# Masking the compressed-attention logits in two steps on two engines instead of one predicated copy

## The chip, the cores and the metric

One core of one Trainium2 chip. The time is the device time of one launch in microseconds; the median of three runs of the kernel before is 1636.28 us (1635.4 to 1638.8). Engines: PE is TensorE, with PEld for its weight loads; DVE is VectorE, ACT ScalarE, POOL GpSimd, SP the engine that issues the DMAs.

## The reference, cut to what matters

A transformer layer on x of 8 x 512 x 256: attention of 16 heads of 16 dimensions in three branches (keys compressed to 32 blocks of 16 tokens, the tokens of the 4 best blocks, a local window) and, beside it, a feed-forward part with a gated MLP and a product-key mixture of 1024 small experts. The change touches the logits of the compressed branch:

```python
s_b = jnp.einsum('bhtd,bhnd->bhtn', q, k_c) / scale
c_ok = pos[:, None] >= blk_end[None, :]
logits_c = jnp.where(c_ok, s_b, NEG)
out_c = jnp.einsum('bhtn,bhnd->bhtd', jax.nn.softmax(logits_c, axis=-1), v_c)
_, top_idx = jax.lax.top_k(logits_c, r_eff)
```

NEG is -1e9. A block counts for a token only if it ends at or before it; the best four of the masked logits choose the blocks of the second branch.

## The kernel before, in words

A first stage projects queries, keys and values and stores them; a last one applies the output projection. Between them lies the long middle stage with 32 steps. A step t handles one unit of attention (one batch entry, four heads: P x TT x HG x NB = 128 x 4 x 4 x 32 logits) and 128 tokens of the feed-forward part. Each engine has its own program for a step, written out by hand in the order in which it runs; between engines only semaphores order the work. `need(eng, name, t)` waits until the named result of step t is done, `done(name, ins)` reports it. The program of step t already does the front part of unit n = t + 1: its compressed logits, the choice of its blocks, the maxima of its scores and its expert candidates. The last step (`tail`) has no n; a `lead` ahead of the loop does the front part of unit 0.

PSUM is used in rings of banks. Q has two banks and the jobs `lc` (compressed logits), then for each head h the jobs `ph3`, `ph0`, `ph1` (scores of all keys, for the maxima per block), then `m0`, `m1`. TensorE fills a job's bank once the job two places before it was read (`wait_free`, `released`). F has two banks for `w0, w1, sim, g0, u0, g1, u1, t0, t1`, the products of the feed-forward part.

What happens around the masking in one step:

- TensorE computes `lc` of unit n (`compressed`, line 1657 the matmul), then the key scores `sim`, blocks of the MLP (`up_rows`, line 1546), and between them the scores of queries and keys (`queries`, 1564).
- VectorE, after four passes over the experts' weights (`expert`, 1423), copies the logits from PSUM to `lc` where `block_ok` is 1 (`compressed`, 1335); elsewhere `lc` keeps the NOT_YET that a memset wrote once. Then `best_blocks` takes the eight largest of each token and head (1345, 16 instructions), and `selection` strikes out the four best (`match_replace`, 1359) in two halves: eight of them before `gate(t, 0)` (1310), eight after the three `block_max` of head 0 (1326). `up` (1317) multiplies the MLP's halves.
- GpSimd waits for the maxima (`top_done`), runs a tiny `pad_wait` (1058) and copies `strike` (1063), which VectorE's `match_replace` waits for; it then subtracts the maximum (`pc`, 1066) and adds up the four heads of expert weights in `weights` (1116), head after head as ScalarE's `share` (1200) of each is done. `candidates` (1087, 1088, 1092) and `silu_weights` (1122) follow.
- ScalarE's second `share(t, 1)` comes after `key_scores(n)`; `weights` of head 1 waits for it (`ms_done`, two counts).

`pad_wait` is an operation on one column that keeps an engine from reading what its own previous operation is still writing.

Of the kernel before, what the change touches and what calls it, by code (L numbers as in the profile page):

```python
# [21 lines left out]
ALU = mybir.AluOpType  # L22
# [5 lines left out]
NB = T // BLK  # L28
WIN = 32
P = 128  # L30
TT = T // P
HG = 4
# [9 lines left out]
NOT_YET = -1.0e9  # L42
LOWEST = -3.0e38
# [109 lines left out]
def build(nc, x, Wq, Wk, Wv, Wo, Wck, Wcv, Wg, bg, Fg, fbg, Fu, fbu, Fd, fbd, Rq, keys, down, up, out):  # L153
# [16 lines left out]
    with outer:  # L170
# [21 lines left out]
        block_ok = sb("block_ok", [P, TT, NB])  # L192
        block_no = sb("block_no", [P, TT, NB])
# [226 lines left out]
        with inner:  # L420
# [54 lines left out]
            constants = sem("constants_t")  # L475
# [365 lines left out]
        with inner:  # L841
# [12 lines left out]
            lc = sb("lc", [P, TT, HG, NB + 4])  # L854
            top = sb("top", [P, TT, HG, 8])
            strike = sb("strike", [P, TT, HG, 8])
# [8 lines left out]
            bmax = sb("bmax", [P, TT, HG, NB])  # L865
# [51 lines left out]
            Q = ring("q", 2, q_jobs, front=q_jobs)  # L917
# [7 lines left out]
            N_NEAR, N_PARTS, N_LATE = 3, 12, 4  # L925
            S = {}
            for name, per, ahead in (
                    ("top_done", 1, 0), ("strike_done", 1, 0),
                    ("pc_in", 1, 0), ("pc_exp", 1, 0), ("cfac_done", 1, 0), ("pc_done", 1, 0),
                    ("smax_done", 1, 0), ("shift_lo", 1, 0), ("shift_done", 1, 0), ("shift_top", 1, 0),  # L930
                    ("xb_done", 1, 0), ("at_sum", 1, 0), ("at_done", 1, 1),
                    ("th_done", 2, 0), ("t8_done", 1, 0), ("xy_in", 1, 0), ("xy_done", 1, 0), ("cand_done", 1, 0),
                    ("c8_done", 1, 0), ("e8_in", 1, 0), ("e8_exp", 1, 0), ("nmax_done", 1, 0), ("sum_done", PH, 0),
                    ("ex_done", PH, 0), ("mw_done", PH, 0), ("ms_done", PH, 0), ("cw_sum", PH - 1, 0), ("csm_done", 1, 0), ("crec_done", 1, 0), ("clast_sum", 1, 0), ("clast_done", 1, 0),
                    ("cw_done", 1, 1), ("tw_done", 2, 0), ("st_at", 16, 1), ("st_y", 16, 1)):
                S[name] = Signal(sem(name), per, ahead=bool(ahead))
# [6 lines left out]
            def need(eng, name, t, n=None):  # L943
                eng.wait_ge(S[name].sem, S[name].at(t, n))
# [4 lines left out]
            def done(name, ins):  # L949
                ins.then_inc(S[name].sem, 1)  # L950
# [87 lines left out]
            def _(pool):  # L1038
# [5 lines left out]
                for r in (Q, K, F, Y):  # L1044
                    for s in r.free:
                        pool.sem_inc(s, 1)
                for m, val in ((lc[:, :, :, 0:NB], NOT_YET), (lc[:, :, :, NB:NB + 4], LOWEST), (strike[:, :, :, 4:8], LOWEST), (bmax[:, :, :, :], 0.0),
                               (shift_l[:, :, :, 2:NB], 0.0), (pto[:, :, :, :], 0.0), (pad[:, 0:4], 0.0),
                               (four[:, :], float(PH))):
                    g_.memset(m, val).then_inc(constants, 1)  # L1050
                pool.sem_inc(armed, 1)
                pool.wait_ge(constants, 8)

                pool.wait_ge(units_in, 16 * 6)

                def pad_wait():

                    g_.tensor_tensor(pad[:, 2:3], pad[:, 3:4], pad[:, 3:4], ALU.add)  # L1058

                def selection(t, now=None):  # L1060
                    need(pool, "top_done", t)
                    pad_wait()
                    done("strike_done", g_.tensor_copy(strike[:, :, :, 0:4], top[:, :, :, 0:4]))
                    if now:
                        K.wait_full(pool, now, "pcT")
                    done("pc_in", g_.tensor_tensor(pc[:, :, :, :], lc[:, :, :, 0:NB],
                                                   top[:, :, :, 0:1].broadcast_to([P, TT, HG, NB]), ALU.subtract))
# [42 lines left out]
                def weights(t, heads):  # L1110

                    for h in heads:
                        need(pool, "ms_done", t, h + 1)
                        if h > 1:
                            need(pool, "cw_sum", t, h - 1)
                        done("cw_sum", g_.tensor_tensor(cw[:, :], mw[:, 0, :] if h == 1 else cw[:, :], mw[:, h, :], ALU.add))  # L1116
# [23 lines left out]
                def lead(n):  # L1140
                    g_.tensor_copy(ko[SP3:P, :, :, :].rearrange("p a h t -> p (a h) t"),
                                   onehot[SP3:P, None, :].broadcast_to([P - SP3, 2 * HG, T])).then_inc(key_blocks, 1)
                    pool.wait_ge(key_blocks, 1)
                    selection(n)
                    candidates(n)

                    block_shares(n)
                    shifts(n)

                def step(t):  # L1150
                    n = None if t.tail else t.next()
                    if n:
                        selection(n, now=t)
                    weights(t, (1, 2, 3))
                    last_expert(t)
                    if n:
                        candidates(n, now=t)
                        result_in(t)
                        block_shares(n)
                        shifts(n)  # L1160
                    else:
                        silu_weights(t)
                        result_in(t)
                    branches(t)
# [3 lines left out]
            def _(act):  # L1168
                s = nc.scalar
                act.wait_ge(armed, 1)  # L1170
                act.wait_ge(constants, 8)

                def head(t, h):

# [121 lines left out]
            def _(dve):  # L1296
                v = nc.vector
                dve.wait_ge(armed, 1)
                dve.wait_ge(constants, 8)
                cn = Chain(dve, near_chain, 9)  # L1300
                cf = Chain(dve, far_chain, 4)

                def pad_wait(own):

                    v.memset(pad[:, own:own + 1], 0.0)
# [25 lines left out]
                def compressed(t):  # L1331

                    Q.wait_full(dve, t, "lc")
                    pad_wait(10)
                    Q.released("lc", v.copy_predicated(
                        lc[:, :, :, 0:NB], block_ok[:, :, None, :].bitcast(mybir.dt.uint32).broadcast_to([P, TT, HG, NB]),
                        Q.bank("lc")[:, :].rearrange("p (i h n) -> p i h n", i=TT, h=HG)))

                def best_blocks(t):

                    Q.wait_read(dve, t, "lc")
                    pad_wait(0)
                    for i in range(TT):
                        for h in range(HG):
                            last = v.max(top[:, i, h, :], lc[:, i, h, 0:NB])  # L1345
                    done("top_done", last)
# [183 lines left out]
            def _(pe):  # L1530
                mm, tr = nc.tensor.matmul, nc.tensor.transpose
                pe.wait_ge(armed, 1)
                pe.wait_ge(units_in, 16 * 6)
                pe.wait_ge(constants, 8)

                def up_rows(t, name, j, k):

# [115 lines left out]
                def compressed(t):  # L1653
                    Q.wait_free(pe, t, "lc")
                    loaded_by(pe, near_in, N_NEAR, t)
                    for i in range(TT):
                        last = mm(Q.bank("lc")[:, P * i:P * i + P], qf[:, t.half, P * i:P * i + P], kc[:, t.half, :],
                                  start=True, stop=True)
                    Q.filled("lc", last)
# [253 lines left out]
```

## Time and profile before

| | |
|---|---|
| median of three runs | 1636.28 us |
| the profiled execution: its own time, its span | 1636.28 us, 1634.6 us |
| TensorE busy | 1516.4 us (93%), mean granted clock 0.965 |
| VectorE busy | 1171.2 us (72%) |
| ScalarE busy | 982.9 us (60%) |
| GpSimd busy | 935.3 us (57%) |
| DMA | 105.09 MB, mean 64 GB/s |

How to read it: a share is of the whole span. The first stage takes about the first 240 us, the last the final 60. In the page's picture of 40 slices TensorE is busy in at least nine tenths of every slice of the middle stage, VectorE in about eight tenths, GpSimd and ScalarE in about six. A matmul's end is modelled, so matmuls overlap in the rows, and a TensorE that is busy need not be at its peak. In the timelines, what stands in brackets is the idle time of the engine ahead of the row and what ended it. The rows that matter stand below.

### The profile page before, as it was taken

The page shows a single profiled execution, that of the slowest core. Times are in us where ns is not written, and L with a number is a line of the kernel's source. Part 1 is how long each engine was busy: PE and PEld are TensorE (multiplying, and loading weights), DVE is VectorE, ACT ScalarE, POOL GpSimd, SP SyncE. Part 2 cuts the span into 40 slices and gives each one's busy share as a digit, 9 for nine tenths or more (in the row PEclk, how much of TensorE's full clock was granted, in tenths as well). Part 3 has the DMA queues.
Part 4 walks back from the last instruction along what each step waited for, and adds up shares of the span by engine and source line. Part 5 has one row for each costly group of instructions (what it writes and reads, how often), then busy time and mean ns, then how long its engine had stood idle before and what let it go on. Part 6 is the DMA issues. An engine that isn't in the chain of part 4 may idle for free. (4 is left out here: it accounts for less than half of the span.)

```text
span 1634.6 us, 42009 instructions
## 1 busy us (share of the span) xinstructions
PE 1516.4 (93%) x14000; PEld 1112.1 (68%) x14096; DVE 1171.2 (72%) x4571; ACT 982.9 (60%) x1784; POOL 935.3 (57%) x855
## 2 busy tenths in 40 slices
PE   3888767999999999999999999999999999999958
PEld 3555554777777777777777777777777777777647
DVE  3444418788888888888888888888888888888612
ACT  0656634666666666666666666666666666666621
POOL 5434434666666666666666666666666666666610
PEclk8888987999999999999999999999999999999989
DMA  6354441111111111111111111111111111111035
GB/s 206 126 186 152 156 153 50 42 41 41 40 40 40 40 40 40 40 40 40 40 40 40 40 40 40 40 40 40 40 40 40 40 40 40 40 41 42 8 120 196
DMA packets 151611, 105.09 MB, mean 64 GB/s; under 512 B 63336, under 2 KB 145688, under 8 KB 151576
## 3 DMA queue, kind: packets, MB, share of 16 engines
q1 hardware_dynamic: 143128, 96.27, 19.5%
q10 hardware_dynamic: 8448, 8.39, 1.6%
q8 instruction: 18, 0.29, 0.1%
q14 instruction: 17, 0.14, 0.0%
HBM read 64.45 MB, written 40.16 MB: 64 GB/s over the span
## 5 line engine op out<-in xcount | busy, mean ns | idle before, releaser
L1092 POOL TENSOR_TENSOR sumxy<-xy 128x1024 f32<-128x1024 f32 x128 | 241.1, 1907 | 0.0
L1326 DVE TENSOR_REDUCE bmax<-q_bank 128x32 f32<-128x512 f32 (+3 forms) x512 | 220.4, 482 | 9.9 <-PE q_bank L1564 7.7
L1179 ACT ACTIVATE pts<-k_bank 128x512 f32<-128x512 f32 (+2 forms) x384 | 177.7, 491 | 50.1 <-PE k_bank L1600 45.6
L1423 DVE SCALAR_TENSOR_TENSOR mw<-sumxy,c,ex 128x1024 f32<-128x1024 f32 x128 | 176.2, 1397 | 5.5 <-ACT ex L1194 3.0
L1116 POOL TENSOR_TENSOR cw<-cw,mw 128x1024 f32<-128x1024 f32 x64 | 150.4, 2350 | 45.1 <-ACT mw L1200 42.6
L1546 PE MATMUL f_bank<-xt,wfg 128*128 128x128 f32 x1024 | 159.7, 284 | 1.8
L1546 PE MATMUL f_bank<-xt,wfu 128*128 128x128 f32 x1024 | 158.7, 277 | 0.0
L1564 PE MATMUL q_bank<-ko,qo 96*128 96x512 bf16 (+3 forms) x512 | 142.3, 305 | 12.4 <-DVE bmax L1326 10.4
L1546 PEld LDWEIGHTS f_bank<-xt,wfu 128*128 128x128 f32 x1024 | 144.5, 191 | 10.0
L1546 PEld LDWEIGHTS f_bank<-xt,wfg 128*128 128x128 f32 x1024 | 140.1, 192 | 10.3
L1194 ACT ACTIVATE ex<-sumxy,nmax 128x1024 f32<-128x1024 f32 x128 | 142.9, 1141 | 6.0 <-DVE mw L1423 3.1
L1200 ACT ACTIVATE mw<-mw,erec 128x1024 f32<-128x1024 f32 x128 | 145.9, 1140 | 0.0
L1058 POOL TENSOR_TENSOR pad<-pad 128x1 f32<-128x1 f32 x32 | 6.2, 194 | 239.9 <-DVE top L1345 239.9
L1717 PE MATMUL y_bank<-wfd,hT 128*128 128x256 f32 x512 | 138.9, 394 | 1.8
L1731 PE MATMUL y_bank<-wup,cwT 128*128 128x256 f32 x512 | 124.4, 386 | 0.0
L1554 PE MATMUL f_bank<-wdn,xt 128*128 128x512 f32 x256 | 121.4, 597 | 0.0
L1600 PE MATMUL k_bank<-qo,ko 128*128 128x384 bf16 (+3 forms) x480 | 120.2, 293 | 0.0
L1350 DVE TENSOR_REDUCE lmax<-q_bank 128x8 f32<-128x512 f32 x64 | 43.5, 691 | 99.8 <-PE q_bank L1586 99.8
L1186 ACT ACTIVATE ptl<-k_bank 128x512 f32<-128x512 f32 x128 | 76.4, 597 | 64.1 <-remote 52.9
L1210 ACT ACTIVATE sw<-f_bank 128x512 f32<-128x512 f32 x64 | 37.9, 592 | 119.7 <-PE f_bank L1554 119.1
L1717 PEld LDWEIGHTS y_bank<-wfd,hT 128*128 128x128 f32 x512 | 89.5, 190 | 22.2 <-DVE hT L1317 9.6
L1239 ACT ACTIVATE qo<-k_bank 32x512 bf16<-32x512 f32 x128 | 75.4, 589 | 43.9 <-PE k_bank L1707 38.7
(233 smaller groups left out, 3637.9 us busy)
## 6 DMA issues: line engine op xcount, KB each, us to landing
qo<-s_qs SPq DMA_DIRECT2D x192, 64.0 KB, 2.2
ko<-s_ks SPq DMA_DIRECT2D x192, 64.0 KB, 2.3
s_qs<-parts SPq DMA_DIRECT2D x8, 768.0 KB, 3.6
s_ks<-parts SPq DMA_DIRECT2D x8, 768.0 KB, 5.6
s_v<-vo SPq DMA_DIRECT2D x8, 544.0 KB, 3.0
vv<-s_v SPq DMA_DIRECT2D x32, 136.0 KB, 2.3
xin<-in_L_attn_x_dram SPq DMA_DIRECT2D x8, 512.0 KB, 6.7
s_xt<-xT SPq DMA_DIRECT2D x8, 512.0 KB, 6.6
```

Source lines behind the costliest of these rows:

```text
L1092: done("sum_done", g_.tensor_tensor(sumxy[:, h, :, :], xy[:, 0, h, 0:XK, None].broadcast_to([P, XK, KEYS]), xy[:, 1, h, None, :].broadcast ...
L1116: done("cw_sum", g_.tensor_tensor(cw[:, :], mw[:, 0, :] if h == 1 else cw[:, :], mw[:, h, :], ALU.add))
L1179: last = s.activation(pts[:, h, OFFS[j]:OFFS[j] + n], bank[:, 0:n], ACT.Exp)
L1194: done("ex_done", s.activation(ex[:, h % 2, :], sumxy[:, h, :, :].rearrange("p a b -> p (a b)"), ACT.Exp, bias=nmax[:, h:h + 1]))
L1200: done("ms_done", s.activation(mw[:, h, :], mw[:, h, :], ACT.Copy, scale=erec[:, h:h + 1], accum_out=csm[:, h:h + 1]))
L1326: last = v.tensor_reduce(bmax[:, i, h, 0:n], Q.bank(job)[:, o:o + n * BLK].rearrange("p (n j) -> p n j", j=BLK), AX.X, ALU.max)
L1423: done("mw_done", v.scalar_tensor_tensor(mw[:, h, :], sumxy[:, h, :, :].rearrange("p a b -> p (a b)"), c8[:, h, 7:8], ex[:, h % 2, :], ALU ...
L1546: last = mm(dst, w_[:, c, o:o + P], xt[:, t.half, c, :], start=False, stop=(c == 1), skip_group_check=True)
L1554: last = mm(F.bank(job)[:, :], xt[:, t.half, c, :], w_[:, c, o:o + 512], start=(c == 0), stop=(c == 1))
L1564: last = mm(bank[:, o:o + n], qo[0:SP3, t.half, h, P * i:P * i + P], ko[0:SP3, t.half, h, 0:n], start=True, stop=(i > 0))
L1717: mm(Y.bank("y")[:, 0:C], hT[:, f, :], wfd[:, f, :], start=(f == 0), stop=False)
L1731: last = mm(Y.bank("y")[:, 0:C], cwT[:, e, :], wup[:, e, :], start=False, stop=(e == 7))
```

## The change

The predicated copy goes. VectorE multiplies the logits by `block_ok` (1 or 0) on their way from PSUM to `lc`, and GpSimd adds `block_no` (0 where the block counts, NOT_YET elsewhere) in place. A new signal `lc_done` reports the addition; VectorE's maxima wait for it, where before they waited for their own engine's copy. VectorE's `pad_wait` ahead of the copy goes too, and so does the memset of `lc` with NOT_YET ahead of the loop. In GpSimd's step the first of the three weight additions moves ahead of the masking and of `selection`. `block_no` and `block_ok` existed before and are made in the first stage as before.

```diff
             for name, per, ahead in (
-                    ("top_done", 1, 0), ("strike_done", 1, 0),
+                    ("lc_done", 1, 0), ("top_done", 1, 0), ("strike_done", 1, 0),
...
-                for m, val in ((lc[:, :, :, 0:NB], NOT_YET), (lc[:, :, :, NB:NB + 4], LOWEST), (strike[:, :, :, 4:8], LOWEST), (bmax[:, :, :, :], 0.0),
+                for m, val in ((lc[:, :, :, NB:NB + 4], LOWEST), (strike[:, :, :, 4:8], LOWEST), (bmax[:, :, :, :], 0.0),
...
-                pool.wait_ge(constants, 8)
+                pool.wait_ge(constants, 7)
...
+                def compressed(t):
+                    Q.wait_read(pool, t, "lc")
+                    done("lc_done", g_.tensor_tensor(lc[:, :, :, 0:NB], lc[:, :, :, 0:NB],
+                                                     block_no[:, :, None, :].broadcast_to([P, TT, HG, NB]), ALU.add))
...
                     pool.wait_ge(key_blocks, 1)
+                    compressed(n)
                     selection(n)
                     candidates(n)
...
                 def step(t):
                     n = None if t.tail else t.next()
-                    if n:
+                    weights(t, (1,))
+                    if n:
+                        compressed(n)
                         selection(n, now=t)
-                    weights(t, (1, 2, 3))
+                    weights(t, (2, 3))
                     last_expert(t)
...
                 def compressed(t):
 
                     Q.wait_full(dve, t, "lc")
-                    pad_wait(10)
-                    Q.released("lc", v.copy_predicated(
-                        lc[:, :, :, 0:NB], block_ok[:, :, None, :].bitcast(mybir.dt.uint32).broadcast_to([P, TT, HG, NB]),
-                        Q.bank("lc")[:, :].rearrange("p (i h n) -> p i h n", i=TT, h=HG)))
+                    Q.released("lc", v.tensor_tensor(
+                        lc[:, :, :, 0:NB], Q.bank("lc")[:, :].rearrange("p (i h n) -> p i h n", i=TT, h=HG),
+                        block_ok[:, :, None, :].broadcast_to([P, TT, HG, NB]), ALU.mult))
 
                 def best_blocks(t):
 
-                    Q.wait_read(dve, t, "lc")
+                    need(dve, "lc_done", t)
                     pad_wait(0)
```

How the order changes on GpSimd, at the head of a step. `cw<-mw` is the first weight addition (head 1), `cw<-cw,mw` the next; rows named ISA are waits on semaphores. Before:

```order
L1058 TENSOR_TENSOR pad<-pad 128x1
L1063 COPY strike<-top 128x16x4
L132 ISA
L1066 TENSOR_TENSOR pc<-lc,top 128x512
L944 ISA
L1116 TENSOR_TENSOR cw<-mw 128x1024
```

With the change:

```order
L1121 TENSOR_TENSOR cw<-mw 128x1024
L136 ISA
L1062 TENSOR_TENSOR lc<-lc,block_no 128x16x32
L944 ISA
L1058 TENSOR_TENSOR pad<-pad 128x1
L1068 COPY strike<-top 128x16x4
L132 ISA
L1071 TENSOR_TENSOR pc<-lc,top 128x512
```

The addition of the first weights went from behind `pc` to the front, and the masking of `lc` stands between it and the strike.

On VectorE, from the last expert pass of a step (`mw`) to the first reductions (`bmax`). Before:

```order
L1423 SCALAR_TENSOR_TENSOR mw<-sumxy,c,ex 128x1024
L132 ISA
L1305 MEMSET pad 128x1
L1335 COPY_PREDICATED lc<-block_ok,q_bank 128x16x32
L136 REGISTER_ALU
L1305 MEMSET pad 128x1
L1345 MAX top<-lc 128x8 x16
L944 ISA
L1305 MEMSET pad 128x1
L1359 MATCH_REPLACE struck<-strike,lc 128x36 x8
L1310 SCALAR_TENSOR_TENSOR hT<-hT,f_bank 128x512
```

With the change:

```order
L1430 SCALAR_TENSOR_TENSOR mw<-sumxy,c,ex 128x1024
L132 ISA
L1342 TENSOR_TENSOR lc<-q_bank,block_ok 128x16x32
L944 ISA
L1313 MEMSET pad 128x1
L1352 MAX top<-lc 128x8 x16
L1313 MEMSET pad 128x1
L1366 MATCH_REPLACE struck<-strike,lc 128x36 x8
L1318 SCALAR_TENSOR_TENSOR hT<-hT,f_bank 128x512
```

The order of the other instructions is the same; between the product and the maxima now stands a wait (L944) for another engine.

## Rows read from the trace of the kernel before

**Rows 1.** The middle of the span by windows: TensorE, its loads, VectorE, ScalarE, GpSimd, clock.
```profile
400.00:1500.00 1100.00, 1093.75 (x11005) 801.20 (x11086) 894.97 (x3588) 719.35 (x1374) 701.16 (x621) 1.00 0.14 41
```

**Rows 2.** Waits from 400 to 1500 us: total, times, longest one.
```profile
PEld y_bank L1717 <- DVE hT L1317: 8.4, 27, 0.3
PEld q_bank L1564 <- DVE bmax L1326: 6.8, 27, 0.3
...
DVE bmax L1326 <- PE q_bank L1564: 5.7, 27, 0.2
...
POOL pad L1058 <- DVE top L1345: 205.4, 27, 8.2
```

**Rows 3.** The line of VectorE's predicated copy: shortest, median, longest in ns.
```profile
L1335 DVE COPY_PREDICATED lc<-block_ok,q_bank x32: 721/724/728, 245.0 to 1502.3; 128x512 f32<-128x512 uint32 x32
```

**Rows 4.** VectorE's timeline in one step: start, duration, what it is.
```profile
808.16 0.72 DVE L1335 COPY_PREDICATED lc<-block_ok,q_bank 128x512 f32<-128x512 uint32 x1
...
809.04 1.48 DVE L1345 MAX8 top<-lc 128x8 f32<-128x32 f32 x15
811.00 0.09 DVE L1359 MATCH_VALUE_LOAD struck<-strike,lc 128x8 f32 x1 [0.49 <-issue]
...
813.00 0.69 DVE L1310 SCALAR_TENSOR_TENSOR hT<-hT,f_bank 128x512 f32<-128x512 f32 x1 [0.59 <-ACT hT L1210]
813.61 0.68 DVE L1326 TENSOR_REDUCE bmax<-q_bank 128x32 f32<-128x512 f32 x1
...
817.05 0.69 DVE L1317 TENSOR_TENSOR hT<-hT,f_bank 128x512 f32<-128x512 f32 x1
...
818.69 1.67 DVE L1326 TENSOR_REDUCE bmax<-q_bank 128x32 f32<-128x512 f32 x4
...
827.23 0.06 DVE L1305 MEMSET pad<- 128x1 f32 x1 [2.25 <-POOL cand L1088]
```

**Rows 5.** ScalarE's timeline in the same step.
```profile
809.21 0.19 ACT L1200 ACTIVATION_READ_ACCUMULATOR mw<-mw,erec 128x1 f32 x1
```

**Rows 6.** GpSimd's timeline in the same step.
```profile
810.60 0.19 POOL L1058 TENSOR_TENSOR pad<-pad 128x1 f32<-128x1 f32 x1 [7.03 <-DVE top L1345]
...
810.91 1.07 POOL L1066 TENSOR_TENSOR pc<-lc,top 128x512 f32<-128x512 f32 x1
811.95 2.36 POOL L1116 TENSOR_TENSOR cw<-mw 128x1024 f32<-128x1024 f32 x1
...
825.25 1.27 POOL L1087 TENSOR_TENSOR xy<-xy,sim 128x512 f32<-128x512 f32 x1
826.47 0.63 POOL L1088 TENSOR_TENSOR cand<-t 128x256 f32<-128x256 f32 x1
...
838.21 1.38 POOL L1075 TENSOR_TENSOR pc<-pc,cfac 128x512 f32<-128x512 f32 x1
```

**Rows 7.** TensorE's timeline in the same step, matmuls, then a weight load.
```profile
814.41 0.61 PE L1546 MATMUL f_bank<-xt,wfu 128*128 128x128 f32 x4
814.86 0.27 PE L1564 MATMUL q_bank<-ko,qo 96*128 96x256 bf16 x1
...
816.07 0.60 PE L1546 MATMUL f_bank<-xt,wfu 128*128 128x128 f32 x4
...
819.41 0.10 PEld L1564 LDWEIGHTS q_bank<-ko,qo 96*128 96x128 bf16 x1 [0.25 <-DVE bmax L1326]
```

**Rows 8.** TensorE's timeline and windows in the projecting stage.
```profile
76.14 5.47 PE L799 MATMUL tbank<-kP,wck 128*128 128x128 f32 x32 [3.60 <-ACT kP L606]
...
77.30:80.60 3.30, 3.30 (x17) 3.30 (x17) 1.92 (x8) 3.25 (x4) 2.20 (x3) 0.50 0.00 0
...
218.70:223.30 4.60, 4.60 (x40) 4.40 (x40) 0.76 (x2) 2.77 (x4) 4.60 (x5) 1.00 0.36 126
...
218.66 3.81 PE L799 MATMUL tbank<-kP,wck 128*128 128x128 f32 x32 [1.54 <-ACT kP L606]
...
227.23 4.99 PE L799 MATMUL tbank<-vT,wcv 128*128 128x128 f32 x28 [3.89 <-ACT vT L627]
```

More of the change, by code:

```diff
@@ L1170, in _ @@
                 act.wait_ge(armed, 1)
-                act.wait_ge(constants, 8)
+                act.wait_ge(constants, 7)
                 def head(t, h):
@@ L1298, in _ @@
                 dve.wait_ge(armed, 1)
-                dve.wait_ge(constants, 8)
+                dve.wait_ge(constants, 7)
                 cn = Chain(dve, near_chain, 9)
@@ L1533, in _ @@
                 pe.wait_ge(units_in, 16 * 6)
-                pe.wait_ge(constants, 8)
+                pe.wait_ge(constants, 7)
                 def up_rows(t, name, j, k):
```

## Prediction, made before the changed kernel was run

> **What bounds the kernel now.** I read the engines' busy time over the long middle first, then the waits there, and then one step in the timelines of four engines. Between 400 and 1500 us TensorE is busy 1093.75 of 1100.00 us at a granted clock of 1.00; VectorE has 894.97 and GpSimd 701.16 [rows 1]. So the span is TensorE's instruction stream, and another engine costs time only where TensorE waits for it. Two such waits stand in every step, and both are short: 6.8 us in 27 steps for `bmax` (0.25 us each) and 8.4 us for `hT` (0.31) [rows 2]. They say that VectorE is just behind TensorE in this stretch, so what delays VectorE there goes straight to the end.
>
> The 32 records of the predicated copy, from 245.0 to 1502.3 us, give the step: 1257.3/31 = 40.56 us [rows 3]. The first stands in the lead, ahead of the loop, the other 31 in steps 0 to 30; the last step has none. I work through the step that begins at 800 us; the waits of rows 2 have the same length in all 27 steps of their window, so one step stands for all.
>
> **The chain before.** VectorE copies at 808.16 (0.72 us), runs its 16 maxima to 810.52, and can start `match_replace` at 811.00, 0.40 us after GpSimd's pad at 810.60 [rows 4, 6]. Its eight end at 812.41, the gate starts at 813.00 after 0.59 us for ScalarE's tanh, and the first reduction of head 0 runs from 813.61 to 814.29 [rows 4]. That one frees the bank which TensorE wants next, at 814.86, with no wait [rows 7]: 0.53 us of slack. In the 0.59 and the 0.53 lies all the room that there is.
>
> **The change part by part.**
>
> *Copy into multiply, and the pad dropped.* A VectorE operation that reads PSUM and SBUF at 128x512 f32 takes 0.69 us (`hT`, 817.05) against the copy's 0.72 [rows 4]. The multiply ends at about 808.85, and 0.04 us is gained per step. The rows hold no multiply of exactly this access pattern, so 0.67 to 0.75 is its range. The memset for the end of the pipeline ran beside the copy: nothing. The removed memset of `lc` and seven constants for eight lie ahead of the loop, at nothing.
>
> *The wait that is added.* The maxima now wait for GpSimd's addition. In GpSimd's queue `weights(t, (1,))` stands ahead of the addition and wants ScalarE's second `share`. ScalarE's record of that ends at 809.21 + 0.19 = 809.40 [rows 5]. A signal between engines takes 0.13 us (`cand` ends at 827.10, VectorE starts at 827.23) [rows 4, 6]. So GpSimd starts at 809.53 and not at 808.9, when the product is there. The weights' addition is 2.36 us [rows 6] and ends at 811.89. Before, it ran behind the strike, where nothing of VectorE waited for it; now it is in the chain.
>
> *The addition itself.* No row has it. GpSimd's operations on 512 elements took 1.27 us (`xy`, two full operands), 1.07 and 1.38 us (`pc`, one operand repeated) [rows 6]. The broadcast of `block_no` is over heads, its innermost 32 numbers are read in full, so `xy` is nearest: 1.27, from 1.05 to 1.40. It ends at 813.16, and VectorE starts its maxima at 813.29. The Trainium skill (GPSIMD Engine Reference, 3.1) counts about 2.6 cycles per element for a GpSimd operation of two inputs. By that this would be an estimate of some 1.1 us, and the forecast would be about 5 us lower; the trace's 1.27 us is somewhat above it.
>
> *Behind it.* What is queued on VectorE behind the waiting maxima: the matches, the gate, all reductions of the step. Maxima 810.52 - 808.88 = 1.64 us, to 814.93. GpSimd's pad 0.08 later, 0.40 to the matches, 1.41 for eight of them: 816.82. The gate and the first reduction are then on this chain: 0.61 and 0.68 us, to 818.11 [rows 4]. TensorE gets the bank 0.04 later (819.37 to 819.41) [rows 4, 7], so its matmul of 814.86 moves to 818.15: a gap of 3.29 us. After that VectorE needs 818.69 - 813.61 = 5.08 us to the first reduction of head 1, less 0.21 us of a wait that no longer arises [rows 2, 4]: it starts at 822.30, and TensorE's load of 819.41 moves to 823.02, by 3.61 us. From there both run on in the old distance, and the rest of the step (GpSimd's candidates, the banks, the next loads) shifts with them. GpSimd has slack: its own longest wait, 205.4 us in 27 steps [rows 2], takes the 1.27 us of new work. The two remaining weight additions come after the strike as before and are early enough: VectorE's `csum` follows its own shifted stream.
>
> Sum of this part: 3.6 us x 31 steps = 112 us. In the lead the addition and its two signals, 1.27 + 2 x 0.13 = 1.5 us, are on VectorE's opening chain. Together 113 us. With the addition at 1.05 or 1.40 it is 106 or 117.
>
> *TensorE's clock.* The gap is new: in the steady part TensorE stood at 1.00 throughout [rows 1]. What does a gap of 3.3 us do? In the projecting stage 32 matmuls of line 799 took 3.81 us after a gap of 1.54 us, at 1.00. After a gap of 3.60 us the same 32 took 5.47 us, with 0.50 in the records from 77.30 to 80.60. After one of 3.89 us 28 of that line took 4.99 us [rows 8]. So a fall to 1.2 GHz costs 5.47 - 3.81 = 1.66 us, and 3.29 us lies much nearer to the gaps with a fall than to the one without. I take a fall in four steps of five, and 1.5 us for it on average, since part of the low stretch may lie in the gap itself. With the full 1.66, TensorE is 3.29 + 1.66 = 4.95 us late. Its two short waits then vanish, and VectorE waits for the rows of `u` instead: these end at 816.07 + 0.60 = 816.67 [rows 7], would end at 821.62 and reach VectorE at about 821.70, where its multiply stood at 817.05 [rows 4]. So a step costs 4.65 us with the full fall, 4.5 with my average one, 3.6 without. The mean is 0.8 x 4.5 + 0.2 x 3.6 = 4.3 us, and 31 x 4.3 + 1.5 = 135 us.
>
> The Trainium skill (TensorE: Matmul & The Clock Gate, What's actually happening) has half clock as the default, released by activity. By that rule a dense kernel can be slowed by a wait in more than the wait; the two gaps above agree, and a kernel that keeps TensorE waiting for less would owe only the 113 us.
>
> The profiled execution took 1636.28 us, which is the median of the three runs too, 1.7 us over its span of 1634.6. So 1636.3 + 135 = 1771 us.
>
> **Rivals.** *The clock holds.* Speaks for it: a gap of 1.54 us did not bring it down, TensorE is dense on either side, and no gap of just 3.3 us is in my rows. Then the cost is the chain alone: 1636.3 + 113 = 1749 us.
>
> *The clock falls and stays low for longer.* With every step at 1.2 GHz twice as long, a step costs another 1.66 us, 31 x 6.3 + 1.5 = 197 us: 1833 us; in half the steps about 1800. Against it: from 77.30 to 80.60 it was low while TensorE was busy, and the 5.47 us of the whole group leave no room for a second such stretch.
>
> *Part of the wait is hidden.* If the second share were finished earlier, because ScalarE runs ahead once TensorE is late, the chain would shorten by up to 0.6 us (then the product's end at 808.85 decides), and with the addition at 1.05 a step costs some 2.8 us: 1725 us. Against it: the share is early in the step, behind the key scores that wait for TensorE itself, so it moves with TensorE.
>
> *Not slower.* The place is the bank of head 0's first reduction. TensorE could be late by nothing if the new chain reached the gate by 813.53, 0.53 us after its old start; then only the 0.04 us per step of the cheaper VectorE operation would be left, 31 x 0.04 = 1 us: 1635 us. It decides where the strike is delayed by less than 0.59 + 0.53 = 1.12 us. The addition alone with its signals is 1.5 us, and the weights ahead of it are 2.36 more.
>
> **How the numbers follow.** The forecast, 1771, has 0.5 with a range of its own of 1760 to 1788; the clock that holds (1749) 0.22; the longer fall (1800 and more) 0.13; the hidden part (1725) 0.1; not slower 0.05. The range leaves out most of the last two and the far end of the longer fall: 1738 to 1806. What a measurement of this kernel can tell from no change is about 0.2%, 3 us. Faster 0.02, same 0.03, slower 0.95.
>
> **What the profile afterwards would show.** A wait of VectorE's maxima for GpSimd's `lc` of 4.4 us in each of 31 steps; a GpSimd `lc` of about 1.27 us directly behind a `cw` of 2.36; gates that no longer wait for ScalarE's tanh; a new wait of TensorE for `bmax` of 3.3 us per step; GpSimd's wait ahead of its pad reduced to about 2 us. If the granted clock in the middle is 1.00, the clock's part falls (1749); if it is about 0.97, it stands. The forecast is wrong as a whole if TensorE's new wait is missing, or if VectorE's wait is under 1.5 us.

## The result and the profile after

The changed kernel takes 1777.96 us (median of 4 runs, 1776.81 to 1783.29) against 1637.13 us of the kernel before in the same comparison: a ratio of 1.0867, 95% interval 1.0841 to 1.0892. It is 141 us slower. The forecast was 1771.

From the page of the changed kernel: span, busy line, and TensorE's busy share and granted clock in 40 slices:

```profile
span 1778.3 us, 42038 instructions
...
PE 1572.6 (88%) x14000; PEld 1151.6 (65%) x14096; DVE 1171.4 (66%) x4539; ACT 988.7 (56%) x1784; POOL 973.9 (55%) x886
...
PE   3888849999999999999999999999999999999877
...
PEclk8889969999999999999999999999999999999989
```

TensorE's share falls from 93% to 88%, yet its row of slices still shows nines throughout the middle: a slice of 44 us hides a stall of 3 us. VectorE has 1171.4 us of work against 1171.2, GpSimd 973.9 against 935.3, the 32 additions of the mask at 1.27 us among it. TensorE's busy time grew by 56 us (1572.6 against 1516.4) though it does the same matmuls: they run slower. The spans differ by 143.7 us, so the other 88 us are time in which TensorE stands.

The waits between 400 and 1600 us (engine, what waited, for whom: total, times, longest), TensorE's weight loads, VectorE, GpSimd:

```profile
PEld q_bank L1571 <- DVE bmax L1334: 77.7, 26, 3.0
...
PEld y_bank L1724 <- DVE hT L1325: 6.0, 26, 0.2
...
DVE top L1352 <- issue: 107.1, 26, 4.3
...
POOL cw L1121 <- ACT mw L1208: 261.6, 53, 6.8
...
POOL pad L1058 <- DVE top L1352: 44.3, 26, 1.7
```

This is the answer to [rows 2]. TensorE waited 0.25 us per step for a reduction; it now waits 77.7/26 = 2.99 us. VectorE's maxima, which had no wait, stand 107.1/26 = 4.1 us, shown as "issue" since the profile doesn't name the signal. GpSimd's wait ahead of its pad went from 7.6 us per step to 1.7, and its long wait is now for ScalarE's `mw` ahead of the first weight addition. The wait moved from the engine that has time to the one that has none.

The product on VectorE, the addition on GpSimd, and the last two reductions of each step (`lmax`), which serve here as the clock of the steps (ns shortest, median, longest; first and last start):

```profile
L1342 DVE TENSOR_TENSOR lc<-q_bank,block_ok x32: 677/682/692, 244.0 to 1643.2; 128x512 f32<-128x512 f32 x32
...
L1062 POOL TENSOR_TENSOR lc<-lc,block_no x32: 1268/1272/1282, 244.8 to 1646.8; 128x512 f32<-128x512 f32 x32
...
L1357 DVE TENSOR_REDUCE lmax<-q_bank x64: 629/692/694, 264.8 to 1674.2; 128x8 f32<-128x512 f32 x64
```

and the same reductions in the kernel before:

```profile
L1350 DVE TENSOR_REDUCE lmax<-q_bank x64: 628/692/694, 266.0 to 1529.0; 128x8 f32<-128x512 f32 x64
```

From the first `lmax`, in the lead, to the last, in step 30, lie 31 steps: 1263.0/31 = 40.74 us before and 1409.4/31 = 45.46 after. That is 4.72 us per step, 146 us; the first `lmax` is 1.2 us earlier, and the part behind the last is 104.1 us in place of 105.6, which brings the 146 down to the 143.7 us by which the spans differ.

One step of the changed kernel, in the order ScalarE's second share, GpSimd, VectorE, TensorE's load (start, duration, what; idle time before it):

```profile
916.43 0.19 ACT L1208 ACTIVATION_READ_ACCUMULATOR mw<-mw,erec 128x1 f32 x1
...
916.70 2.34 POOL L1121 TENSOR_TENSOR cw<-mw 128x1024 f32<-128x1024 f32 x1 [6.83 <-ACT mw L1208]
919.00 1.27 POOL L1062 TENSOR_TENSOR lc<-lc,block_no 128x512 f32<-128x512 f32 x1
921.98 0.19 POOL L1058 TENSOR_TENSOR pad<-pad 128x1 f32<-128x1 f32 x1 [1.70 <-DVE top L1352]
...
915.65 0.68 DVE L1342 TENSOR_TENSOR lc<-q_bank,block_ok 128x512 f32<-128x512 f32 x1
920.32 0.19 DVE L1352 MAX8 top<-lc 128x8 f32<-128x32 f32 x1 [3.98 <-issue]
...
922.38 0.09 DVE L1366 MATCH_VALUE_LOAD struck<-strike,lc 128x8 f32 x1 [0.49 <-issue]
...
923.71 0.68 DVE L1318 SCALAR_TENSOR_TENSOR hT<-hT,f_bank 128x512 f32<-128x512 f32 x1
...
925.04 0.10 PEld L1571 LDWEIGHTS q_bank<-ko,qo 96*128 96x128 bf16 x1 [2.99 <-DVE bmax L1334]
```

It is to be read as a chain. The share ends at 916.62, GpSimd starts its weights at 916.70, the mask at 919.00, VectorE its maxima at 920.32, GpSimd its pad at 921.98, VectorE the matches at 922.38 and the gate at 923.71, and TensorE gets its bank at 925.04 after 2.99 us. The gate no longer has a wait for ScalarE ahead of it, as it had in [rows 4].

In the step before, the same piece of VectorE looks like this:

```profile
869.02 0.68 DVE L1342 TENSOR_TENSOR lc<-q_bank,block_ok 128x512 f32<-128x512 f32 x1
873.96 0.19 DVE L1352 MAX8 top<-lc 128x8 f32<-128x32 f32 x1 [4.26 <-issue]
```

From the product to the maxima are 4.67 us in the one step and 4.94 in the other, and so by turns throughout. In both TensorE stands 2.99 us. The kernel before has the same alternation, at the gate: in the step after that of [rows 4] its wait for ScalarE is 0.32 us and not 0.59.

```profile
853.83 0.69 DVE L1310 SCALAR_TENSOR_TENSOR hT<-hT,f_bank 128x512 f32<-128x512 f32 x1 [0.32 <-ACT hT L1210]
```

TensorE's granted clock (the third figure from the right) in two neighbouring steps:

```profile
920.00:924.90 4.90, 2.24 (x20) 1.81 (x18) 4.10 (x36) 2.62 (x7) 3.20 (x5) 1.00 0.00 0
925.70:928.90 3.20, 3.20 (x16) 2.57 (x15) 2.75 (x25) 2.58 (x5) 0.12 (x1) 0.52 0.00 0
929.30:960.00 30.70, 30.59 (x311) 21.34 (x312) 23.94 (x67) 17.52 (x32) 19.83 (x18) 1.00 0.19 54
873.00:878.00 5.00, 2.83 (x23) 2.29 (x23) 3.55 (x36) 3.11 (x8) 3.30 (x5) 1.00 0.00 0
878.50:884.50 6.00, 5.81 (x26) 4.16 (x27) 4.58 (x32) 2.80 (x5) 2.38 (x2) 0.50 0.00 0
885.30:910.00 24.70, 24.59 (x284) 17.94 (x284) 18.14 (x59) 12.16 (x24) 17.08 (x17) 1.00 0.15 44
```

The first three windows belong to the step with the load at 925.04, the other three to the step ahead of it. In both the clock is at its 2.4 GHz level into the stall and falls to 1.2 GHz about its end, for some 3.4 us in the later step and some 6.8 us in the earlier one; these are called short and long falls below. The trace has such a fall in each of the 26 steps between 400 and 1600 us, 17 times short and 9 times long, and the mean clock from 400 to 1500 us is 0.95; in the kernel before it is 1.00 [rows 1]. The lengths of the steps, from one `lmax` to the next, show what a fall costs:

```profile
854.31 1.36 DVE L1357 TENSOR_REDUCE lmax<-q_bank 128x8 f32<-128x512 f32 x2 [3.21 <-PE q_bank L1593]
...
900.67 1.36 DVE L1357 TENSOR_REDUCE lmax<-q_bank 128x8 f32<-128x512 f32 x2 [3.21 <-PE q_bank L1593]
...
945.81 1.36 DVE L1357 TENSOR_REDUCE lmax<-q_bank 128x8 f32<-128x512 f32 x2 [3.21 <-PE q_bank L1593]
```

The step with the long fall lasts 46.36 us (854.31 to 900.67), the one with the short fall 45.14. In all 26 the lengths repeat within 0.02 us: 45.03, 46.36, 45.14.

### The profile page after: what moved, and what is told of

The parts are those of the page before. It is cut to its first block and busy times, and to the rows that moved or that the text cites. A ratio compares the mean times of both kernels' runs of the same rounds, so it can differ in the third digit from the quotient of the medians.

```text
span 1778.3 us, 42038 instructions
## 1 busy us (share of the span) xinstructions
PE 1572.6 (88%) x14000; PEld 1151.6 (65%) x14096; DVE 1171.4 (66%) x4539; ACT 988.7 (56%) x1784; POOL 973.9 (55%) x886
## 5 line engine op out<-in xcount | busy, mean ns | idle before, releaser
L1571 PE MATMUL q_bank<-ko,qo 96*128 96x512 bf16 (+3 forms) x512 | 147.4, 315 | 97.7 <-DVE bmax L1334 97.7
L1121 POOL TENSOR_TENSOR cw<-mw 128x1024 f32<-128x1024 f32 x32 | 75.0, 2344 | 205.6 <-ACT mw L1208 205.6
L1553 PE MATMUL f_bank<-xt,wfg 128*128 128x128 f32 x1024 | 171.8, 299 | 1.8
L1553 PE MATMUL f_bank<-xt,wfu 128*128 128x128 f32 x1024 | 172.9, 295 | 0.0
L1553 PEld LDWEIGHTS f_bank<-xt,wfu 128*128 128x128 f32 x1024 | 160.0, 209 | 11.9
L1553 PEld LDWEIGHTS f_bank<-xt,wfg 128*128 128x128 f32 x1024 | 153.9, 208 | 12.4
L1352 DVE MAX8 top<-lc 128x8 f32<-128x32 f32 x512 | 50.6, 177 | 129.2 <-issue 129.2
L1607 PE MATMUL k_bank<-qo,ko 128*128 128x384 bf16 (+3 forms) x480 | 130.5, 316 | 0.0
L1571 PEld LDWEIGHTS q_bank<-ko,qo 96*128 96x128 bf16 x512 | 52.0, 102 | 110.1 <-DVE bmax L1334 106.8
```

The costliest lines, as they stand in the source:

```text
L1553: last = mm(dst, w_[:, c, o:o + P], xt[:, t.half, c, :], start=False, stop=(c == 1), skip_group_check=True)
L1571: last = mm(bank[:, o:o + n], qo[0:SP3, t.half, h, P * i:P * i + P], ko[0:SP3, t.half, h, 0:n], start=True, stop=(i > 0))
L1607: last = mm(bank[0:m, o:o + n], ko[:, t.half, h, P * i:P * i + m], qo[:, t.half, h, P * i:T], start=True, stop=True)
```

## The experiments

All comparisons are with the kernel before on the same chip. The theory at the start of the experiments had two parts. The chain: what counts is how late `strike` is, less the slack behind it. The clock: the stall on TensorE, once long, brings the clock down and so costs more than itself. Rivals were that the mask's trip to GpSimd, the order of its queue or VectorE's load counts by itself, and that the clock adds nothing.

**The order alone.** The kernel before, with this:

```diff
+                    weights(t, (1,))
                     if n:
                         selection(n, now=t)
-                    weights(t, (1, 2, 3))
+                    weights(t, (2, 3))
```

> The kernel before with one line of the change alone: GpSimd's first weight addition stands ahead of the strike; the predicated copy stays. Theory (a serial chain with slack that is used once): the addition ends at 811.89 and the pad that stood at 810.60 starts then, so the strike is 1.29 us late. 0.59 us of it is hidden in VectorE's wait for the tanh, and 0.21 in its wait for the second scores of head 0: about 0.5 us per step, 31 steps, 15 us: 1652 us, TensorE's clock at 1.00 in the middle. Rival A (every delay of the strike goes to the end): 1.29 x 31 = 40 us, 1677 us. Rival B (the order does no harm, the addition of the mask does all): 1637 us.

Measured: 1641.35 us against 1635.64, ratio 1.0031 (1.0019 to 1.0043).

```profile
PEld q_bank L1565 <- DVE bmax L1327: 12.0, 27, 0.5
...
L1351 DVE TENSOR_REDUCE lmax<-q_bank x64: 628/692/694, 265.6 to 1535.1; 128x8 f32<-128x512 f32 x64
```

TensorE's wait for the reductions went from 0.25 to 12.0/27 = 0.44 us per step, and a step is (1535.1 - 265.6)/31 = 40.95 us, 0.21 longer. The step was expected to grow by 0.5. GpSimd's pad ahead of the strike, 2.44 us behind the start of the copy before, stands 3.61 and 3.34 us behind it by turns (814.39 against 810.78, 855.40 against 852.06): 1.17 and 0.90 us late, 1.04 in the mean and not 1.29. Nearly all of it is hidden, yet a rest is measured, so both rivals fall. The slack is about as large as I had it (0.8); the lateness was smaller.

**The addition alone, ahead of all weights.** The changed kernel, with this:

```diff
-                    weights(t, (1,))
                     if n:
                         compressed(n)
                         selection(n, now=t)
-                    weights(t, (2, 3))
+                    weights(t, (1, 2, 3))
```

> The changed kernel with GpSimd's first weight addition back behind the strike, so that the mask is added as soon as VectorE has its product. Theory: the product ends at 808.85, GpSimd adds from 808.98 to 810.25, VectorE's maxima start at 810.38 in place of 808.93, 1.45 us late; less 0.59 and 0.21 of slack 0.65 us per step, 20 us, and 1.5 us in the lead: 1659 us. No fall of the clock. Rival A (the mask's trip to GpSimd is the cause, wherever it stands in the queue): above 1720 us. Rival B (all delay counts): 1.45 x 31 = 45 us, 1683 us. With the first experiment it tells how the 141 us are shared between the queue order and the addition: by the theory neither part alone costs more than 25 us.

Measured: 1649.63 us, ratio 1.0082 (1.0059 to 1.0106). VectorE's wait ahead of the maxima and TensorE's for the reductions:

```profile
DVE top L1351 <- issue: 37.6, 27, 1.4
...
PEld q_bank L1570 <- DVE bmax L1333: 17.3, 40, 0.5
```

VectorE stands 1.39 us per step, and TensorE 17.3 us in 27 steps where it was 6.8. The kernel was expected at 1659 us; a step grew by 0.45 us where 0.65 were expected. The two halves of the change cost 5.7 and 14 us one by one and 141 together. Shared slack is only a part of that: the delays of the two, 1.04 and 1.30 us, add up to 2.34, but in the changed kernel the maxima are 4.03 us late in the mean. Alone, the weights' addition ran beside VectorE's maxima; together with the mask's, it and its wait for ScalarE stand ahead of them. The clock comes on top.

**Both operations on VectorE.** GpSimd's order as before, the addition behind VectorE's product:

```diff
+                    pad_wait(10)
+                    done("lc_done", v.tensor_tensor(lc[:, :, :, 0:NB], lc[:, :, :, 0:NB],
+                                                    block_no[:, :, None, :].broadcast_to([P, TT, HG, NB]), ALU.add))
                     need(dve, "lc_done", t)
```

> The mask in two steps as in the changed kernel (multiply, then add block_no), but both on VectorE, and GpSimd's order as in the kernel before. VectorE has about 0.6 to 0.7 us more work ahead of its maxima and no wait for another engine. Theory: 0.59 us of slack ahead of the gate and 0.21 behind it cover it: 1637 us, plus 0.7 in the lead, no difference above 0.2% or at most 0.1 us per step (1640 us). Rival (VectorE is as good as the bound, its work counts in full): 31 x 0.65 = 20 us, 1657 us.

Measured: 1635.55 us against 1635.64, ratio 0.9998 (0.9988 to 1.0007). The same arithmetic at no cost: the 0.7 us more of VectorE per step vanish in the slack, and the rival falls.

**TensorE kept busy through the stall.** The changed kernel with matmuls that nothing reads ahead of the one that waits, 24 of them:

```diff
+                            if n and h == 0 and part == 2:
+                                for _ in range(24):
+                                    mm(Y.bank("y")[:, C:2 * C], identb[:, :], window_st[:, None, :].broadcast_to([P, 2, P]),
+                                       start=True, stop=True, skip_group_check=True)
                             if n and part < 3:
                                 queries(n, h, part)
```

> The changed kernel with 24 matmuls of 256 columns on TensorE in each of the 31 steps, just ahead of the one that waits for VectorE's first reduction; they write to the unused half of the y bank and nothing reads them. At 0.107 us each they fill 2.6 of the 2.8 to 3.0 us for which TensorE stands. Theory (the fall of the clock costs what is above the chain's 3.6 us per step, measured 4.57): the clock stays at 1.00 and the time falls by 31 x 1.0 = 30 us to about 1748 us, though TensorE does more work. Rival A (the clock doesn't matter, the chain itself costs 4.57 us per step): 1778 us or slightly more. Rival B (the fillers come too late or run at 1.2 GHz and delay the rest): above 1780 us.

Measured: 1735.32 us, ratio 1.0603 (1.0576 to 1.0629).

```profile
400.00:1500.00 1100.00, 1088.84 (x10876) 801.63 (x10875) 824.90 (x3300) 668.47 (x1276) 679.90 (x601) 1.00 0.14 38
...
PEld q_bank L1571 <- DVE bmax L1334: 22.8, 50, 0.5
...
DVE top L1352 <- issue: 103.3, 25, 4.3
...
L1357 DVE TENSOR_REDUCE lmax<-q_bank x64: 627/692/694, 265.8 to 1627.6; 128x8 f32<-128x512 f32 x64
```

The clock of the middle is 1.00 again, VectorE's wait is as long as in the changed kernel (4.1 us per step), and TensorE does 744 matmuls more; still the kernel is 43 us faster than the changed one (30 were expected, from a chain taken at 3.6 us per step). That is the clock's part by itself. A step is (1627.6 - 265.8)/31 = 43.93 us, so the chain without the clock costs 3.19 us per step, and the clock 45.46 - 43.93 = 1.53.

The same with 12:

> The changed kernel with 12 filler matmuls per step in place of 24: they fill 1.3 us, and 1.7 us of the gap remain. If the clock's fall needs a long gap it holds here too and the time is that of 24 fillers, 1735 us; if any gap of over a microsecond does it, the time stays near 1778 us; in between, some steps fall: the granted clock of the middle says how many.

Measured: 1734.61 us, ratio 1.0604 (1.0582 to 1.0625), the clock at 1.00 in every window of half a microsecond from 400 to 1500 us. The wait left is 1.77 or 1.78 us in each step, none brings the clock down, and half the fillers do as much as all.

**Only late, nothing else.** The kernel before, with 2, 4, 5 and 6 reductions on VectorE ahead of its maxima (shown with four; their results go to a new tile `dly` that nothing reads):

```diff
                     Q.wait_read(dve, t, "lc")
+                    for k in range(4):
+                        v.tensor_reduce(dly[:, k, :], wfd[:, 0:2, :].rearrange("p f (a c) -> p (f a) c", c=64), AX.X, ALU.max)
                     pad_wait(0)
```

> The kernel before, with two more reductions (128x512, result unused) on VectorE ahead of its maxima in each unit: no change of GpSimd's order, no signal added. Each takes 0.67 us behind another, so the strike is 1.34 us late. Theory: what counts is how late the strike is, whatever makes it so. The order alone made it 1.17 us late and cost 0.19 us per step; 1.34 then costs 0.36 us per step, 11 us, and 1.3 us in the lead: 1648 us, clock at 1.00 in the middle. Rival (extra work on VectorE counts by itself, in full): 1.34 x 31 = 42 us, 1678 us.

Measured: 1647.12 us, ratio 1.0070 (1.0053 to 1.0088). As the theory had it, and the rival's 1678 is excluded.

> The same with four reductions: the strike is 2.68 us late, TensorE stands about 1.6 us at head 0's reduction in each step. Theory of the chain: 2.68 - 0.98 = 1.7 us per step, 53 us, and 2.7 in the lead: 1691 us where the clock holds, as after the gap of 1.54 us in the rows of before. If gaps of this length bring the clock down as those of 2.8 us do, 1.4 us more per step: 1734 us. The granted clock in the middle tells which.

Measured: 1688.76 us, ratio 1.0322 (1.0302 to 1.0341). The middle of the span, the four reductions, TensorE's wait:

```profile
400.00:1500.00 1100.00, 1063.12 (x10684) 774.23 (x10683) 920.14 (x3562) 694.81 (x1326) 674.01 (x598) 1.00 0.14 39
...
914.45 2.46 DVE L1344 TENSOR_REDUCE dly<-wfd 128x8 f32<-128x512 f32 x4
...
PEld q_bank L1567 <- DVE bmax L1327: 46.7, 52, 1.5
```

The clock held from 400 to 1500 us, with waits of 1.2 and 1.5 us by turns. It fell once behind that, at 1558 us, in a step in which TensorE waited 3.48 us.

> The same with five: strike 3.35 us late, TensorE stands for about 2.3 us per step, between the 1.5 to 1.7 us at which the clock held in all steps and the 2.8 at which it fell in all. Chain: 31 x 2.37 + 3.4 = 77 us: 1713 us if the clock holds, 1756 us if it falls in every step, in between if in some; I expect some, 1735 us. The granted clock of the middle says which.

Measured: 1723.54 us, ratio 1.0547 (1.0530 to 1.0564). The time lies between the 1713 us of no fall and the 1756 of a fall in every step, and nearer to the first than expected. TensorE waits 1.81 and 2.09 us by turns. In the 27 steps that begin between 400 and 1550 us the clock fell 11 times, 5 times at the shorter wait and 6 times at the longer; a twelfth fall, at 1593 us, came at a wait of 3.28 us. Two steps with the shorter wait, the first with a fall and the second without:

```profile
503.20 0.10 PEld L1567 LDWEIGHTS q_bank<-ko,qo 96*128 96x128 bf16 x1 [1.81 <-DVE bmax L1327]
503.90:507.30 3.40, 3.40 (x17) 2.73 (x16) 2.89 (x26) 2.71 (x5) 2.64 (x2) 0.50 0.00 0
...
417.29 0.10 PEld L1567 LDWEIGHTS q_bank<-ko,qo 96*128 96x128 bf16 x1 [1.80 <-DVE bmax L1327]
418.00:421.40 3.40, 3.40 (x30) 2.91 (x29) 3.28 (x29) 3.23 (x8) 3.19 (x2) 1.00 0.00 0
```

The lengths of the steps lie in two groups, 42.8 to 43.1 us without a fall and 43.95 to 44.25 with one: a short fall costs 1.15 us. So in this range the length of the wait alone does not decide.

> The kernel before with six reductions ahead of VectorE's maxima (result unused), no change of GpSimd's order, no addition, no new signal: the strike is 4.02 us late, as in the changed kernel (about 3.9). Theory: lateness of the strike alone makes the 141 us. The chain costs 4.02 - 0.98 = 3.04 us per step, TensorE stands for 2.9 us in each, the clock falls in each step as in the changed kernel and takes another 1.4: 31 x 4.44 + 4 in the lead = 142 us: 1777 us, granted clock of the middle about 0.95. Rival (the clock's fall has to do with the changed kernel's own order or with GpSimd): 31 x 3.04 + 4 = 98 us: 1734 us at 1.00.

Measured: 1758.85 us, ratio 1.0754 (1.0736 to 1.0772).

```profile
400.00:1500.00 1100.00, 1037.29 (x10026) 758.51 (x10095) 908.72 (x3413) 662.24 (x1251) 635.07 (x565) 0.96 0.13 37
...
907.74 3.65 DVE L1344 TENSOR_REDUCE dly<-wfd 128x8 f32<-128x512 f32 x6
...
PEld q_bank L1567 <- DVE bmax L1327: 63.4, 25, 2.7
```

The clock fell in all 27 steps from 400 to 1600 us, at waits of 2.40 and 2.68 us by turns, with GpSimd's order and the predicated copy as they were: a late VectorE does it alone, and the rival that ties it to the changed kernel's order falls. The 1777 us of the expectation were missed, for two reasons. Reductions one behind the other take 3.65/6 = 0.61 us and not 0.67, so that the maxima start 3.57 us late and not 4.02, with 4.03 in the mean in the changed kernel. And only 3 of the 27 falls are long ones, where the changed kernel has 9 of 26.

What the runs say together; "late" is the start of VectorE's maxima behind the start of its copy or product, less the 0.77 us of the kernel before (for the order alone: GpSimd's pad, less 2.44), in the mean over the steps; the step is the mean from `lmax` to `lmax` between 400 and 1500 us, less the 40.83 of the kernel before:

| kernel | late, us | step longer by, us | steps with a fall |
|---|---|---|---|
| both on VectorE | 0.68 | 0.00 | none |
| the order alone | 1.04 | 0.19 | none |
| 2 reductions | 1.19 | 0.34 | none |
| the addition alone | 1.30 | 0.45 | none |
| 4 reductions | 2.38 | 1.52 | none |
| the change, 24 fillers | 4.03 | 3.17 | none |
| 5 reductions | 2.97 | 2.60 | 11 of 27 |
| 6 reductions | 3.57 | 3.98 | 27 of 27 |
| the change | 4.03 | 4.70 | 26 of 26 |

Where no fall is, the step grows by the lateness less 0.85 or 0.86 us, whatever makes the lateness, and by nothing where the lateness is smaller than that. The steps without a fall in the kernel with five reductions (42.95 us in the mean) lie on the same line: 2.97 - 0.85 = 2.12. The three rows with falls lie above it, by 0.5, 1.3 and 1.5 us.

**A kernel that beats both.** If TensorE's two short waits per step in [rows 2] come from VectorE's stretch behind the gate, and VectorE idles ahead of the gate (0.59 and 0.32 us by turns), then work can move from the one to the other:

```diff
-                        selection(n, (0, 1))
+                        selection(n, range(0, 11))
                     gate(t, 0)
...
-                        selection(n, (2, 3))
+                        selection(n, range(11, 16))
```

> The kernel before, with eleven of VectorE's sixteen match_replace ahead of the first gate and five behind the first reductions, in place of eight and eight. The three more take 3 x 0.165 = 0.5 us and fit into the 0.59 us for which VectorE waits for ScalarE's tanh; the stretch behind, in which TensorE waits 0.25 us for a reduction and 0.31 us for hT, gets shorter by 0.5 us. Theory (TensorE's two short waits per step are what is left to gain, and they come from VectorE's stretch): 0.25 to 0.5 us per step, 8 to 15 us: 1621 to 1628 us, and both waits gone or under 0.1 us. Rival (the waits are covered by something else that is as late, GpSimd's candidates above all): under 3 us, 1634 to 1637 us.

Measured: 1626.70 us against 1635.60, ratio 0.9946 (0.9933 to 0.9959), at the slower end of the expectation. Of TensorE's two waits for VectorE one is left in the middle:

```profile
PEld y_bank L1717 <- DVE hT L1317: 6.3, 27, 0.2
```

And with `up(t, 1)` ahead of `best_pairs(n)`:

```diff
                         unselected(n, now=t)
-                        best_pairs(n)
                     up(t, 1)
+                    if n:
+                        best_pairs(n)
```

> The kernel with eleven and five matches (1626.7 us) and, besides, VectorE's second multiplication of the MLP's halves ahead of best_pairs, for which it waits 2.25 us for GpSimd's candidates in each step. Theory: TensorE's last wait for VectorE, 0.23 us per step for hT, is made by that wait ahead of the multiplication; it goes, 31 x 0.23 = 7 us: 1620 us. best_pairs is then at most as late as the end of that multiplication, and GpSimd reads its result 6 us later: no new wait. Rival (the multiplication has to wait for TensorE's rows of u itself and pushes best_pairs and the reductions of head 3 behind): 1627 us or more.

Measured: 1621.53 us against 1635.28, ratio 0.9918 (0.9903 to 0.9933). VectorE's timeline there:

```profile
816.76 0.42 DVE L1366 TENSOR_SCALAR unsel<-struck 128x512 bf16<-128x512 f32 x1
817.88 0.69 DVE L1317 TENSOR_TENSOR hT<-hT,f_bank 128x512 f32<-128x512 f32 x1 [0.70 <-PE f_bank L1546]
819.33 0.22 DVE L1411 MAX8 c<-cand 128x8 f32<-128x64 f32 x1 [0.77 <-issue]
```

The multiplication for `hT` does wait 0.70 us for TensorE's rows, as the rival said, but it does so inside the time in which VectorE used to wait for GpSimd, of which 0.77 us are left behind it. TensorE has no wait for VectorE in the middle any more.

## Why the prediction was right, and where it wasn't

*What bounds the kernel, and which wait would appear where.* This held. The new wait is TensorE's for the reduction of head 0 (2.99 us, forecast 3.29), made by the serial chain through GpSimd's queue, and VectorE's wait for the mask is 4.1 us (forecast 4.4). The lateness alone, made by other means, costs the same kind of time.

*The chain, forecast 3.6 us per step.* Mis-sized by 0.4: the fillers' kernel shows 3.19. The mask's addition was right, 1.272 us against 1.27. The handovers were too dear. From the share's end to the gate I had 7.42 us (809.40 to 816.82), the trace has 7.09 (916.62 to 923.71). The two signals take 0.08 and 0.05 us and not 0.13 each. An operation can start before the record of the one ahead of it ends: the weights hold up the mask for 2.30 us and not 2.36, and the matches hold up the gate for 1.33 us and not 1.41. The maxima take 1.58 us; my 1.64 counted from the end of the copy. That makes the 0.33 us. The rest lies between the first reductions of heads 0 and 1: 4.78 us in the fillers' kernel (638.47 to 643.25), where I had 5.08 - 0.21 = 4.87.

One step did not stand for all, as I had it. The end of the share stands 1.24 and 0.96 us behind VectorE's copy by turns, and the gate waits 0.59 and 0.32 us. The two go together, so the sum came to the same. The 0.85 us of the table are nearly made up by them: 0.45 us of waiting at the gate in the mean, the 0.21 behind it, the 0.08 of the matches and the 0.09 between the first reductions.

*The lead, forecast 1.5 us.* This missed: it costs nothing. VectorE in the lead of the changed kernel, and one row of the kernel before:

```profile
244.00 0.69 DVE L1342 TENSOR_TENSOR lc<-q_bank,block_ok 128x512 f32<-128x512 f32 x1 [9.21 <-PE q_bank L1664]
246.15 0.19 DVE L1352 MAX8 top<-lc 128x8 f32<-128x32 f32 x1 [1.46 <-issue]
...
247.89 0.22 DVE L1402 MAX8 t<-sim 128x8 f32<-128x64 f32 x1 [0.16 <-issue]
```

```profile
249.06 0.22 DVE L1395 MAX8 t<-sim 128x8 f32<-128x64 f32 x1 [1.67 <-issue]
```

VectorE waits 1.46 us for the mask, but before it waited 1.67 us a moment later for the key scores; that wait shrank to 0.16. The opening of VectorE itself began a microsecond earlier (244.00 against 245.04), so it is the distance that counts: 3.89 us from the product to the key maxima (`t<-sim`), 4.02 before. I had put the addition on the path without asking what VectorE stood for behind it.

*The clock, forecast to fall in four steps of five at 1.5 us of TensorE's work, worth 0.7 us per step on average.* The mechanism held and the size did not. The clock fell in every step, and in a third of them it stayed low for long, which I had as a rival with a chance of 0.13 and an argument against it from a single group of matmuls [rows 8]. Against the fillers' 44.01 us a short fall costs 1.0 to 1.1 us (45.03 and 45.14); that is what the full fall came to in the sum, 4.65 - 3.6 = 1.05. A long one costs 2.35 (46.36); the mean over 31 steps is 1.53. What was too small was the share of steps with a fall (four in five), the 1.5 us taken for the average one, and the long ones at nothing. The clock of the middle, expected at about 0.97, was 0.95.

So the clock's term was too small by 0.8 and the chain's too large by 0.4, per step, and the lead's 1.5 us too much. The forecast's 135 us and the 141 measured are near to each other by luck, because these errors have different signs: 31 x 0.4 = 13 us down, 31 x 0.8 = 25 us up, 1.5 down, and 2.7 down by which the lead and the end became shorter. That leads from 135 to the 143.7 us between the profiled spans within a microsecond.

*The rivals.* "The clock holds" (1749) is excluded by the granted clock, and even its number would have been 1735. "Part of the wait is hidden" (1725) as well: the second share moves with TensorE, and ends 0.97 and 1.25 us behind VectorE's product by turns, as it did behind the copy. "Not slower" needed a lateness below the slack; the kernel with both operations on VectorE is that case.

*What stays open.* The traces tell the long falls from the short ones by their start. Where the clock fell 0.4 us or more ahead of the load that ends TensorE's wait, it stayed low for long: all 9 in the changed kernel, some 0.66 us ahead of it, and all 3 in the kernel with six reductions, 0.41 us ahead. Where it fell 0.14 us ahead of that load or later, the fall was short, 52 times in the three kernels with falls. The runs do not tell what sets the moment of the fall, nor why it falls at all in 11 of 27 steps with waits of 1.81 and 2.09 us and in none with 1.78. Between 2.09 us and the 2.40 from which it fell each time there is no run.

## What to carry to other kernels

An engine with long idle times is no free place for work that a busier engine waits for: what it costs is the whole trip, its queue included, less the slack behind the wait. Two moves that are harmless one by one may use the same slack, and may put in a row what ran side by side. Where TensorE is the bound, keep each of its stalls short, or keep it busy through them; here a stall that grew from 0.25 to 3 us cost a further half of itself in the clock. And read VectorE's idle time just ahead of the stretch in which TensorE waits for it: moving three small operations there was worth 0.5%, and with one more reorder 0.8%.

## What the runs showed of the hardware that I had not expected

Twelve matmuls that nothing reads, per step, made the changed kernel 43 us faster, 1777.96 to 1734.61 us: more work on the bounding engine, less time. Nor did it take a stall of 3 us to lose the clock: with waits of 1.2 and 1.5 us, or 1.78, it fell in no step from 400 to 1500 us, with 1.81 in 5 steps of 14, with 2.09 in 6 of 13, with 2.40 and more in all. And the lengths of the steps under it form a pattern that repeats in threes (45.03, 46.36, 45.14 us), the same within 0.02 us from 400 to 1600 us.
